# New q/k/v pieces and queues, one transfer of constants, redrawn engine orders, and q's cosine products on VectorE

## The edit

q/k/v weights are laid out on the host as three column groups (k and v, first half of q, second half of q), each in two pieces of 128 rows by 512 contiguous values that hold two row blocks of 256 columns. Before, only k and v were such pairs, gathered by rows of 256 values, and each of the four q pieces held one row block of all 512 columns. Pieces 0 and 1 are issued by ScalarE. The tables of cosines, extras, picks and indices come as one transfer, and the identity is made on GpSimd. The cosine products of q go from GpSimd to VectorE. The lists of all engines and the banks are new; of these only the beginnings are shown for TensorE and VectorE.

```diff
         def layer_chunks(wq, wo):
             c = []
-            for h in (slice(0, 2), slice(2, 4)):
-                c.append((wq[P * h.start:P * h.stop, D:QKV_W].rearrange("(c p) n -> p c n", p=P), WQh[:, h, D:QKV_W],
-                          WQl[:, h, D:QKV_W], D))
-            c += [(wq[k * P:k * P + P, 0:D], WQh[:, k, 0:D], WQl[:, k, 0:D], D) for k in range(KC)]
+            for g, cols in enumerate((slice(D, QKV_W), slice(0, 256), slice(256, D))):
+                for h in range(2):
+                    rows, place = slice((2 * g + h) * P, (2 * g + h + 1) * P), (slice(None), slice(2 * h, 2 * h + 2), cols)
+                    c.append((wq[rows, :], WQh[place], WQl[place], D))
...
-            x_load(0); const("iden"); w_load(0); w_load(1); x_load(1); w_load(2); w_load(3); const("trig"); const("ext"); w_load(4)
-            w_load(5); const("pick"); w_load(6); w_load(7); w_load(8); w_load(9); const("lowb")
-            const("iota"); const("bias"); w_load(10); w_load(11); w_load(12); w_load(13); w_load(14); w_load(15)
+            x_load(0); x_load(1); w_load(2); const_load("const"); w_load(3); w_load(4); w_load(5); w_load(6); w_load(7)
+            w_load(8); w_load(9); const_load("lowb"); const_load("bias"); w_load(10); w_load(11); w_load(12); w_load(13); w_load(14); w_load(15)
...
-            def project(s, h, o, cols):
+            def project(s, g, h, o, cols):
 
                 w.wait_ge(S["a_lo"], 2 * s + h + 1)
+                w.wait_ge(*split(joint_chunk(s, g, h)))
                 for k in (2 * h, 2 * h + 1):
-                    w.wait_ge(*split(joint_chunk(s, k, cols.start == D)))
...
-            warm(5, 0); a_t(0, 0, 1); a_t(0, 1, 2); warm(2, 0); kv(0, 0, 1, ("a_lo", 1)); kv(0, 1, 1); warm(2, 0)
-            a_t(1, 0, 2, ("a_lo", 2)); a_t(1, 1, 3); kv(1, 0, 4); warm(1, 0); kv(1, 1, 4)
-            q(0, 0, 1, ("v_copy", 1), ("k_copy", 1)); q(0, 1, 5); k_t(0, 1, ("q_copy", 1))
+            warm(5, 1); warm(2, 4); a_t(0, 0, 1); a_t(0, 1, 0); warm(2, 4); warm(1, 2); a_t(1, 0, 2); a_t(1, 1, 5)
+            kv(0, 0, 7); kv(0, 1, 7); q(0, 0, 0, 3); q(0, 0, 1, 3); q(0, 1, 0, 6); q(0, 1, 1, 6); q(1, 0, 0, 0)
+            q(1, 0, 1, 0); kv(1, 0, 5); kv(1, 1, 5); q_t(0, 0, 7, ("v_copy", 1), ("k_copy", 1)); k_t(0, 2)
...
+            def first_load(k):
+                w.at(e.dma_start(Land[:, k % LAND, 0:chunks[k][3]], chunks[k][0])).then_inc(S[f"w{k}"], 16)
+
...
+            first_load(0); first_load(1); table(); w_hi(0); w_hi(1); a_hi(0, 0, 1); a_hi(0, 1, 0); w_hi(2); ext_set(0)
+            w_hi(3); a_hi(1, 0, 2); a_hi(1, 1, 5); w_hi(4); v_copy(0, 7); w_hi(5); k_copy(0, 7); w_hi(6)
...
+            def q_cos(s, c):
+                w.wait_ge(S["c_const"], 16)
+                w.wait_ge(S["q_hi"], max(2 * s + c - 1, 0))
+                w.wait_ge(S["q_lo"], max(2 * s + c - 1, 0))
+                w.wait_ge(S["q_copy"], 2 * s + c + 1)
+                cosines(w, e, s, slice(256 * c, 256 * c + 256)).then_inc(S["q_cos"], 1)
...
-            a_stats(0); a_norm(0); w_lo(0); a_lo(0, 0, 1); a_lo(0, 1, 2); w_lo(1); a_stats(1); a_norm(1); w_lo(2)
-            w_lo(3); a_lo(1, 0, 2); w_lo(4); a_lo(1, 1, 3); w_lo(5); k_cos(0); k_sin(0); k_roped(0); k_lo(0)
+            a_stats(0); a_norm(0); w_lo(0); a_stats(1); a_norm(1); a_lo(0, 0, 1); a_lo(0, 1, 0); w_lo(1); w_lo(2)
+            w_lo(3); a_lo(1, 0, 2); w_lo(4); w_lo(5); k_cos(0); k_sin(0); q_cos(0, 0); q_sin(0, 0); a_lo(1, 1, 5); k_roped(0)
...
             def nm_zero():
                 w.at(e.memset(idle[:, :], 0.0)).then_inc(S["idle_zero"], 1)
+                w.at(e.memset(iden[:, :], 1.0)).then_inc(S["iden_ones"], 1)
+                w.wait_ge(S["iden_ones"], 1)
+                w.at(e.affine_select(out=iden[:, :], in_=iden[:, :], compare_op=ALU.is_equal, fill=0.0, base=0,
+                                pattern=[[1, P]], channel_multiplier=-1)).then_inc(S["iden"], 1)
...
-            nm_zero(); ones(); a_rstd(0); a_rstd(1); q_cos(0, 0); q_cos(0, 1); q_cos(1, 0); q_cos(1, 1); w_lo(6)
-            w_lo(7); w_lo(8); w_lo(9); w_lo(10); w_lo(11); causal(0, 0); causal(0, 1); causal(0, 2); causal(0, 3)
-            w_lo(12); causal(1, 0); w_lo(13); causal(1, 1); w_lo(14); w_lo(15); causal(1, 2); w_lo(16); causal(1, 3)
-            w_lo(17); f_rstd(0); w_lo(18); w_lo(19); w_lo(20); w_lo(21); w_lo(22); w_lo(23); w_lo(24)
-            f_rstd(1); w_lo(25); w_lo(26); w_lo(27); a_rstd(2); q_cos(2, 0); a_rstd(3); q_cos(2, 1)
+            nm_zero(); ones(); a_rstd(0); a_rstd(1); causal(0, 0)
+            causal(0, 1); w_lo(6); causal(0, 2); causal(0, 3); causal(1, 0); causal(1, 1); w_lo(7); w_lo(8); w_lo(9)
+            causal(1, 2); w_lo(10); w_lo(11); causal(1, 3); w_lo(12); w_lo(13); f_rstd(0); w_lo(14); w_lo(15)
+            w_lo(16); w_lo(17); w_lo(18); w_lo(19); w_lo(20); f_rstd(1); w_lo(21); a_rstd(2); w_lo(22); w_lo(23)
```

More of the change, by code:

```diff
@@ L211, in x_load, with const_load @@
                 w.at(e.dma_start(X[:, i, :], x_in[P * i:P * i + P, :])).then_inc(S[f"x{i}"], 16)
[L213 to L217, removed]
+            def const_load(name):
+                dst, src = {"const": (const, const_in), "bias": (bias, bias_in), "lowb": (WL, wl)}[name]
+                w.at(e.dma_start(dst[:, :], src)).then_inc(S["c_" + name], 16)
             def w_load(k):
@@ L275, in kv, with q @@
                 released(free)
-                ins = project(s, h, bank(t)[:, 0:QKV_W - D], slice(D, QKV_W))
+                ins = project(s, 0, h, bank(t)[:, 0:QKV_W - D], slice(D, QKV_W))
                 if h:
                     ins.then_inc(S["kv"], 1)
-            def q(s, c, t, *free):
+            def q(s, c, h, t, *free):
                 released(free)
-                for h in range(2):
-                    ins = project(s, h, bank(t)[:, 0:256], slice(256 * c, 256 * c + 256))
-                ins.then_inc(S["q"], 1)
+                ins = project(s, 1 + c, h, bank(t)[:, 0:256], slice(256 * c, 256 * c + 256))
+                if h:
+                    ins.then_inc(S["q"], 1)
             def k_t(s, t, *free):
@@ L411, in _ @@
[L411 to L415, removed]
@@ new lines, in _ @@
+            q(1, 1, 0, 1); q(1, 1, 1, 1); q_t(0, 1, 7, ("q_op", 1)); scores(0, 0, 0, 0, ("q_copy", 3))
+            scores(0, 0, 1, 6); q_t(0, 2, 2); q_t(0, 3, 3); k_t(1, 1, ("q_copy", 4)); scores(0, 1, 0, 4)
+            scores(0, 1, 1, 0, ("maxima", 1)); scores(0, 2, 0, 2, ("q_op", 3)); q_t(1, 0, 7)
+            scores(0, 2, 1, 3, ("q_op", 4)); warm(2, 5, ("v_copy", 2), ("k_copy", 2)); max_t(0, 0, 4, ("maxima", 3))
+            scores(0, 3, 0, 5); max_t(0, 1, 6); scores(0, 3, 1, 0); warm(2, 1, ("k_op", 4)); q_t(1, 1, 7, ("q_op", 5))
@@ new lines, in _ @@
+            scores(1, 0, 0, 1); logits(0, 0, 0, 2, ("maxima", 6)); scores(1, 0, 1, 5, ("maxima", 7))
+            scores(1, 0, 2, 4); warm(1, 6, ("max_rows_0", 2)); logits(0, 1, 0, 0, ("maxima", 9))
+            scores(1, 0, 3, 5, ("maxima", 10)); scores(1, 1, 0, 7, ("q_op", 6)); q_t(1, 2, 6)
+            scores(1, 1, 1, 3, ("probs", 1)); q_t(1, 3, 2); max_t(0, 2, 4, ("maxima", 11))
+            scores(1, 1, 2, 5, ("maxima", 12)); max_t(0, 3, 0, ("probs", 2)); scores(1, 1, 3, 7, ("maxima", 13))
@@ new lines, in _ @@
+            scores(1, 2, 0, 6, ("q_op", 7)); max_t(1, 0, 3, ("maxima", 14)); scores(1, 2, 1, 2, ("q_op", 8))
+            warm(1, 1); pv(0, 0, 0, 1); logits(0, 2, 0, 4, ("max_rows_0", 3), ("maxima", 15))
+            max_t(1, 1, 2, ("maxima", 18)); scores(1, 2, 2, 0, ("max_rows_0", 4)); logits(0, 3, 0, 6)
+            scores(1, 2, 3, 3, ("max_rows_1", 1)); scores(1, 3, 0, 1, ("pv_copy", 1))
+            logits(1, 0, 1, 4, ("probs", 3)); pv_t(0, 0, 2, ("max_rows_1", 2)); scores(1, 3, 1, 0, ("maxima", 19))
@@ new lines, in _ @@
+            logits(1, 1, 1, 6, ("probs", 4)); scores(1, 3, 2, 3, ("maxima", 20)); max_t(1, 2, 5, ("probs", 5))
+            heads_t(0, 0, 4); pv(0, 1, 0, 2); logits(1, 0, 0, 0, ("maxima", 22)); logits(1, 1, 0, 6, ("probs", 6))
+            pv_t(0, 1, 2, ("pv_copy", 2)); scores(1, 3, 3, 3, ("maxima", 23))
+            logits(1, 2, 1, 4, ("heads_lo", 1), ("max_rows_1", 3)); pv(1, 0, 1, 1, ("probs", 7)); pv(1, 0, 0, 1)
+            max_t(1, 3, 0); heads_t(0, 1, 7); o_proj(0, 0, 6); pv_t(1, 0, 2); logits(1, 3, 1, 4, ("probs", 9))
@@ new lines, in _ @@
+            o_proj(0, 1, 6); logits(1, 2, 0, 0); heads_t(1, 0, 7); logits(1, 3, 0, 2); pv(1, 1, 1, 4, ("probs", 10))
+            f_t(0, 0, 6, ("attn_x", 1)); pv(1, 1, 0, 4); f_t(0, 1, 5); gate(0, 0, 2); pv_t(1, 1, 7, ("heads_lo", 3))
+            base(0, 0, 3); gate(0, 1, 2); heads_t(1, 1, 7, ("heads", 4)); o_proj(1, 0, 4); o_proj(1, 1, 4)
+            base(0, 1, 3); low_t(0, 2, ("gate_low", 1)); base(0, 2, 3); base(0, 3, 3); f_t(1, 0, 1)
+            f_t(1, 1, 4, ("attn_x", 2)); low_rank(0, 0, 3); low_rank(0, 1, 3); gate(1, 0, 5); gate(1, 1, 5)
@@ new lines, in _ @@
+            base(1, 0, 2); base(1, 1, 2); base(1, 2, 2); a_t(2, 0, 3, ("ffn_x", 2)); a_t(2, 1, 7); low_t(1, 0)
```

(72 more changed lines are left out.)

193 lines of the change are left out of this document (50 added, 143 removed).

## The program it belongs to

```python
x = x + attn_a(layernorm(x), w_qkv, w_o)          # causal over 256 tokens
x = x + ffn(layernorm(x), gate_w, base_w, base_b, lora_A, lora_B)
x = x + attn_b(layernorm(x), wq, wk, wv, wo)      # 4 x 128 as (B, S) in its own
x = x + ffn(layernorm(x), ...)                    # setup; x here is (8, 256, 512)

def attn(x):                                      # 32 heads of 16, 8 key/value heads
    q, k, v = split(x @ w_qkv)
    q, k = rope(q), rope(k)                       # x1*cos - x2*sin, x1*sin + x2*cos
    p = softmax(causal(q @ k.T / sqrt(16)))
    return (p @ v) @ w_o

def ffn(x):                                       # 8 experts, top 2, rank 16
    w, sel = top_k(x @ gate_w.T, 2); w_full = scatter(softmax(w), sel)
    low = einsum('bsd,erd->ebsr', x, lora_A)
    return x @ base_w.T + base_b + 2 * einsum('ebsr,eor,bse->bso', low, lora_B, w_full)
```

## Where the time went without the edit

| | before |
|---|---|
| median of 3 runs | 136.77 us (136.55 to 137.39) |
| profiled execution, its own time | 136.75 us |
| its span on the slowest core | 135.2 us |
| busy PE / DVE / ACT / POOL | 120.0 / 96.2 / 87.4 / 60.4 us |
| PE's share of the chain that ended last | 46% |
| DVE's, ACT's, POOL's, DMA's share of it | 19%, 11%, 9%, 6% |
| PE idle until DVE's `TL` (low parts), in all | 6.5 us in 4 waits, the longest 3.1 us |
| DMA in all | 8.46 MB |

### Its profile

The page is one execution under the profiler, slowest core; times in us unless marked ns, Lnnn a source line. Parts: engine busy times, 40 slices in busy tenths (PEclk is TensorE's granted clock), DMA queues, the critical chain, the costliest instruction groups (busy, mean ns, idle before and its releaser), DMA issues.

```text
span 135.2 us, 2134 instructions; the slowest of 8 cores (132.2 to 135.2 us)
## 1 busy us (share of the span) xinstructions
PE 120.0 (89%) x724; PEld 90.8 (67%) x724; DVE 96.2 (71%) x222; ACT 87.4 (65%) x182; POOL 60.4 (45%) x70
## 2 busy tenths in 40 slices
PE   5947399797999999999978999997899999979990
PEld 4735399696867448288866989984375554868880
DVE  0456636699999983667698794799989833586852
ACT  4053947979999999962613188899997695111200
POOL 6303005189454988999993170251357060033000
PEclk9999869999999999999999999999999999999999
DMA  3698860001730254348200000000000000000004
GB/s 86 135 289 260 206 202 5 2 2 43 165 144 5 71 123 118 105 134 185 45 0 0 0 0 5 0 2 2 0 0 0 5 0 0 0 0 0 5 0 155
DMA packets 6427, 8.46 MB, mean 63 GB/s; under 512 B 1040, under 2 KB 3344, under 8 KB 6416
## 3 DMA queue, kind: packets, MB, share of 16 engines
q1 hardware_dynamic: 6416, 8.32, 22.8%
HBM read 7.79 MB, written 0.52 MB: 61 GB/s over the span
## 4 chain that ended last, share of the span: by engine, by line
PE 46%; DVE 19%; ACT 11%; POOL 9%; DMA 6%; issue 3%; SPq 3%; DVEq 0%; ACTq 0%
PE PP L247 40%; DVE NM L737 8%; POOL WQl L165 6%; DMA Land<-in_wqa 6%; ACT QT L568 2%; DVE Qr L712 2%; PE PP L297 2%; ACT QT L480 2%; DVE QT L744 2%; ACT PT L577 1%; ACT Qf L506 1%; SPq L222 1%; PE PP L347 1%; SPq L217 1%; DVE TL L671 1%
## 5 line engine op out<-in xcount | busy, mean ns | idle before, releaser
L737 DVE TENSOR_REDUCE NM<-PP 128x2 f32<-128x512 f32 (+1 forms) x48 | 30.2, 682 | 1.5 <-PE PP L247 1.1
L891 POOL TENSOR_SCALAR_AFFINE_SELECT PT<-PT 128x1024 f32<-128x1024 f32 x16 | 17.5, 1104 | 17.1 <-ACT PT L577 17.0
L577 ACT ACTIVATE PT<-PP 128x1024 f32<-128x1024 f32 x24 | 23.7, 1030 | 1.4 <-PE PP L247 1.1
L247 PE MATMUL PP<-WQh,TH 128*128 128x256 f32 x48 | 15.2, 316 | 5.0 <-DVE TL L671 5.0
L194 POOL TENSOR_TENSOR Qr<-Qf,trig 128x256 f32<-128x256 f32 x8 | 7.1, 894 | 26.5 <-ACT Qf L506 23.1
L247 PE MATMUL PP<-KD,QT 128*128 128x256 f32 (+1 forms) x64 | 16.6, 363 | 1.0 <-ACT QT L480 0.8
L480 ACT ACTIVATE TH<-PP 128x256 fp32r<-128x256 f32 x24 | 8.4, 381 | 12.7 <-PE PP L261 8.2
L247 PE MATMUL PP<-QT,KD 128*128 128x512 f32 x48 | 16.1, 423 | 0.2
L247 PE MATMUL PP<-WQl,TH 128*128 128x256 f32 x48 | 14.1, 293 | 0.0
L247 PE MATMUL PP<-WQh,TL 128*128 128x256 f32 x48 | 14.1, 293 | 0.0
L247 PEld LDWEIGHTS PP<-WQh,TH 128*128 128x128 f32 x48 | 9.8, 204 | 5.9 <-DVE TL L671 3.3
(11 more groups left out here) (88 smaller groups left out, 273.5 us busy)
## 6 DMA issues: line engine op xcount, KB each, us to landing
Land<-in_wqa SPq DMA_DIRECT2D x6, 256.0 KB, 7.6
Land<-in_wqb SPq DMA_DIRECT2D x6, 256.0 KB, 2.6
Land<-in_woa SPq DMA_DIRECT2D x4, 256.0 KB, 4.9
Land<-in_wb SPq DMA_DIRECT2D x4, 256.0 KB, 3.5
Land<-in_wob SPq DMA_DIRECT2D x4, 256.0 KB, 3.1
X<-in_x SPq DMA_DIRECT2D x2, 256.0 KB, 5.2
out<-X SPq DMA_DIRECT2D x4, 128.0 KB, 1.8
Land<-in_wg SPq DMA_DIRECT2D x4, 68.0 KB, 2.4
```

What stands on the lines that cost most here:

```text
L247: return w.at(e.matmul(o, lhs, rhs, start=start, stop=stop, skip_group_check=True))
L577: w.at(e.activation(PT[:, n % RING, :], two(t), ACT.Exp, scale=HD ** -0.5)).then_inc(S["probs"], 1)
L737: w.at(e.tensor_reduce(o, bank(t).rearrange("q (j a t) -> q j a t", j=reps, a=2), AX.X, ALU.max)).then_inc(S["maxima"], 1)
L891: w.at(e.affine_select(out=blk, in_=blk, compare_op=ALU.is_ge, fill=0.0, base=0, pattern=[[0, 8], [1, P]], channel_multiplier=-1)).then_in ...
```

## A guess before measuring

Tensor engine waiting for weights and tokens until 15.66 us, then dense VectorE and tensor engine from 30 us; 2.5 + 0.7 - 0.8 + 1.1 = 3.5 us off 136.8 gives 133.3 us, range 130.3 to 136.3 us.

## On the chip

Change in run time: -6.6%.

The kernel after takes 127.81 us (median of 4 runs, 127.33 to 128.09) against 136.66 us before: 8.85 us less, a ratio of 0.934 (95% interval 0.929 to 0.938). That is faster than the whole range of the prediction.

What follows compares the result with a forecast made beforehand.

Steps and rivals of the forecast that it cites:

- The start: Before 15.66 us the tensor engine waits for weights and tokens; earlier transfers give 2.5 us, less lost clock 0.7 us.
- The bigger rows of the pieces: Weight transfers at the start: larger rows counted together with the earlier transfers in one gain of 2.5 us.
- the lost clock: Tensor engine at 0.83 of full clock from 10 to 20 us: a loss of 1.7 us, 0.7 us counted back.
- The orders: Redrawn engine lists may close part of the tensor engine's idle at 90 to 100 us: 1.1 us gained.
- The cosines: Eight cosine products of q moved to VectorE add 3.4 us of work; net cost 0.8 us after 2.6 us back.
- stretched neighbours: VectorE products slowed beside GpSimd's products, up to 1.50 and 0.83 us; some four such stretches give back about 2.6 us.
- GpSimd's halves: GpSimd's run of weight halves between its two scale factors, 7.95 us in the chain, keeps length seven: no gain taken.
- The way to the other side: Cosines fill VectorE's full stage, swallowing the earlier start; a wrong queue order costs 1 us: 138.5 us; over 1% slower, chance 0.10.

## Review

### Why the prediction was wrong

**The outcome.** The forecast was 133.3 us with a range of 130.3 to 136.3; the kernel takes 127.81 us. The direction was right, the gain of 8.85 us is two and a half times the 3.5 us forecast, and the range missed it. The main cause is the redrawn lists of the engines, with the banks and q pieces that go with them. The old kernel given only the new transfers and the VectorE cosines took 137.76 us, no faster than before, and the new kernel with the old transfers put back still took 129.28 us. The new lists keep the tensor engine, VectorE and ScalarE busy from 11 us on. With three of the old start orders put back into the new kernel (GpSimd's low halves ahead of the masks, the second tile's k and v before q, ScalarE's high halves under the rope, which is the turning of q and k) it took 131.69 us: 3.9 us, every mark of the trace later by that, and less than half of the gain. The second part is the clock on the slowest cores, which the old start lowered. No run tells the lists from the q pieces and banks.

**Where the 9.0 us between the last sums of the slowest cores lie.** Old kernel, core 1: 132.18 us; old kernel, core 7, the slowest at full clock: 129.96 us. Of these 2.2 us, 1.5 us are the clock (the same 26 matmuls took 5.12 and 3.57 us) and 0.7 us a later landing of weights on core 1. New kernel: 123.20 us, 6.8 us before core 7. Of the 6.8 us, 3.7 are there when the first q leaves the projections (18.55 against 14.86 us), 5.7 at the first maximum (28.12 against 22.40 us), 4.1 at the end of the first layer's attention (52.02 against 47.89 us) and 6.8 at the last sum. So 2.6 us lie behind the first layer's attention: 1.0 us up to the end of the first feed-forward (72.97 against 67.82 us) and 1.6 us in the second pair of layers. The new kernel with the three old orders has its last sum at 127.11 us, which leaves 2.9 us that no run split.

**The start, put at 2.5 us from transfers and 0.7 us from the clock.** The new kernel with the old transfers took 129.28 us, so the new queues are worth 1.5 us, and most of that is the clock: in its profiled execution five of eight cores had 0.985 to 0.987, and the slowest of them took 127.8 us against 126.6 us for the slowest at full clock. The bigger rows of the pieces, which the 2.5 us also held, stayed in that run and were not tested. (Four tables became one transfer, not five; the count of issues was right.) The forecast sized the lost clock at 1.7 us, which the 1.5 us of the 26 matmuls bear out, but counted only 0.7 us of it back; in the new kernel no core is below 0.995, so all of it came back.

**The orders, put at 1.1 us and at the idle of 90 to 100 us: the step that failed.** The sum was made from what the diff names (queues, transfers, cosines), and the lists were taken as a detail with a small gain late in the kernel. That late gain was about right (1.6 us in the second pair of layers); the gain of the lists in the start was put at nothing. The profile before spoke against that: from 10 to 20 us the tensor engine, VectorE and ScalarE were busy 6.90, 5.78 and 6.20 of 10 us. The weights explain only part of it: with the same old transfers, the new lists bring the first q out at 15.32 us on a core at full clock, where the old lists had it at 18.55 us. The runs sized single orders, each put back into the new kernel: the second tile's k and v before q, 129.35 us; high halves of pieces 9 to 11 early, 128.72 us; k and v before the second tile's tokens, 128.58 us; all against 127.81 us. One more order shows in the traces and was not run: the old ScalarE list rounds the fifth piece, landed at 13.51 us on core 1, and copies the extras before the second tile's tokens get their high part at 14.79 us; the new list takes those tokens ahead of the fifth piece.

**The cosines, put at a net cost of 0.8 us (3.4 us of work, less 2.6 us of stretched neighbours): wrong in size, and in part for a wrong reason.** Put back on GpSimd alone, the new kernel took 127.94 us: no cost, no gain. The longest stretched sum, 1.50 us, was put down to a cosine product. It ran at 28.95 us, and what ran beside it from 28.71 us was a run of four weight halves on GpSimd. The true neighbour was to be found in GpSimd's list of the same stretch.

**GpSimd's halves, taken as worth nothing because the run between its two scale factors keeps its length of seven.** That run, at 57 us, was in the chain and is not in the chain of the new kernel, but the halves that a reader has to watch are those beside the rope. In the old kernel the cosine products stood ahead of them, and they reached one sum only (1.50 us instead of 0.42). With the cosines moved away they slide under the rope: the old kernel with the new transfers and the VectorE cosines then had four products of 1.39 to 1.52 us and took 137.76 us, and 136.00 us with the halves held back. In the new kernel, which holds them back too, three of them put ahead of the first mask cost 3.1 us (130.91 us).

**The way to the other side** was told as cosines in VectorE's full stage plus a wrong order, at 138.5 us. It did not come true, since the orders came with it; but the old kernel with only the new transfers and the VectorE cosines did take 137.76 us, 0.8% slower than before (0.4 to 1.2%). So the parts that the diff's summary names first would, alone, have lost time.

### What to carry to other kernels

When three engines are each a third idle in one stretch, size the order first: put the producer whose result feeds the longest chain ahead (here q before the other tile's k and v), and move work that nobody needs yet out of that stretch on every engine. Work taken off an engine lets what stands behind it start earlier, and that can do harm: here GpSimd's weight halves came to stand beside VectorE's products with two SBUF inputs. Look up what ran beside each stretched instruction. Where the metric is the slowest of eight cores, a lean stretch of the tensor engine can cost twice, once as a wait and once in the clock of the cores that lose it (here 1.5 us); judge transfers and orders together, for an earlier transfer can just uncover the next wait.
